# Attention of a second block: one score product for two heads, probabilities from a second, turned product that subtracts the maximum by extra rows, and a closing norm on other engines

**Profiler page.** How to read it: one execution, slowest core, us unless ns; L and a number is a source line. 1 busy time by engine, 2 the same in 40 slices (tenths; PEclk the granted TensorE clock), 3 DMA queues, 4 the chain that set the end, 5 groups by cost and what they waited for, 6 DMA issues and landing times.

```text
span 1528.9 us, 25914 instructions
## 1 busy us (share of the span) xinstructions
PE 1372.1 (90%) x9365; PEld 1090.1 (71%) x9365; DVE 866.8 (57%) x2296; ACT 803.0 (53%) x1266; POOL 692.0 (45%) x856
## 2 busy tenths in 40 slices
PE   5898999999999999999999978898979888888867
PEld 3666777777777777777777767676767677767655
DVE  3766647548548457466556454647384746465551
ACT  3556655756746746656657526362535444453611
POOL 2788767758658758668768510101010101010110
PEclk9999999999999999999999989998999998999988
DMA  8654426325425534345263275856665747474510
GB/s 252 109 112 76 92 29 98 84 30 98 98 41 79 103 55 72 84 76 98 37 117 85 29 161 84 180 89 137 93 154 73 160 62 166 56 158 79 69 42 14
DMA packets 102537, 142.56 MB, mean 93 GB/s; under 512 B 22114, under 2 KB 49906, under 8 KB 102402
## 3 DMA queue, kind: packets, MB, share of 16 engines
q1 hardware_dynamic: 102402, 140.82, 49.6%
HBM read 98.27 MB, written 41.98 MB: 92 GB/s over the span
## 4 chain that ended last, share of the span: by engine, by line
PE 56%; DVE 18%; ACT 12%; POOL 7%; issue 3%; DMA 2%; SPq 1%; DVEq 0%; ACTq 0%; POOLq 0%
PE dense L589 15%; PE dense L569 13%; PE turned L669 9%; DVE shifted L1082 5%; PE pv L684 5%; PE score L657 4%; POOL shifted L472 3%; PE score L703 3%; ACT hidden L853 2%; PE turned L712 2%; POOL bias L465 2%; ACT L853 2%; DVE stats L968 2%; ACT L888 2%; DVE x_norm L978 2%
## 5 line engine op out<-in xcount | busy, mean ns | idle before, releaser
L1082 DVE CUSTOM_DVE_ANT_0 shifted<-score,bias 128x512 f32<-128x512 f32 x512 | 332.7, 687 | 258.4 <-PE score L657 156.8
L472 POOL TENSOR_SCALAR shifted<-shifted,row_max 128x512 f32<-128x512 f32 x512 | 358.3, 712 | 222.1 <-DVE row_max L1082 219.9
L872 ACT ACTIVATE probs<-turned 128x512 f32<-128x512 f32 x512 | 278.1, 596 | 213.3 <-PE turned L669 211.7
L669 PE MATMUL turned<-ident,shifted 128*128 128x128 f32 x2048 | 269.7, 274 | 7.5 <-POOL shifted L472 6.8
L669 PEld LDWEIGHTS turned<-ident,shifted 128*128 128x128 f32 x2048 | 233.3, 141 | 56.5 <-issue 26.7
L589 PE MATMUL dense<-w_down,hidden 128*128 128x256 f32 x1024 | 247.0, 385 | 12.1 <-ACT hidden L853 12.1
L465 POOL TENSOR_SCALAR bias<-dist,scale 128x1024 f32<-128x1024 f32 x192 | 218.4, 1138 | 21.0 <-DMA down_bias<-in_L_cond_b 21.0
L657 PE MATMUL score<-k_rows,q_rows 65*128 65x512 f32 x512 | 205.3, 456 | 23.6 <-DVE row_max L1082 10.5
L589 PEld LDWEIGHTS dense<-w_down,hidden 128*128 128x128 f32 x1024 | 185.6, 191 | 51.1 <-issue 16.3
L569 PE MATMUL dense<-feat_m,w_up 128*128 128x512 f32 x768 | 192.7, 404 | 8.4 <-DVE feat_m L1046 6.1
L888 ACT ACTIVATE probs<-turned 128x512 f32<-128x512 f32 x128 | 76.4, 597 | 202.8 <-PE turned L712 202.4
(11 more groups left out here) (114 smaller groups left out, 1556.6 us busy)
## 6 DMA issues: line engine op xcount, KB each, us to landing
q_rows<-qk_halves SPq DMA_DIRECT2D x256, 128.0 KB
k_rows<-qk_halves SPq DMA_DIRECT2D x256, 128.0 KB
qk_halves<-qk_high SPq DMA_DIRECT2D x64, 256.0 KB, 3.0
qk_halves<-qk_low SPq DMA_DIRECT2D x64, 256.0 KB, 3.0
x_in_t<-in_x SPq DMA_DIRECT2D x8, 512.0 KB, 3.6
x_res<-in_x SPq DMA_DIRECT2D x8, 512.0 KB, 8.3
x_mid<-x_norm SPq DMA_DIRECT2D x8, 512.0 KB, 3.5
x_in_t<-x_mid SPq DMA_DIRECT2D x8, 512.0 KB, 9.1
```

What stands on the lines that cost most here:

```text
L472: ins = pool.tensor_scalar(shifted[:, u % 3, i, :], shifted[:, u % 3, i, :], -1.0, row_max[:, t % 6:t % 6 + 1], ALU.mult, ALU.add)
L669: mm = pe.transpose(turned_bank[z % 2][:, HALF * kk + P * i:HALF * kk + P * i + P], shifted[:, u % 3, i, P * kt:P * kt + P], ident[:, :])
L872: act.activation(probs[:, u % RING, 2 * pair:2 * pair + 2, :], turned_bank[z % 2][:, :].rearrange("p (a c) -> p a c", a=2), ACT.Exp)\
L1082: dve.tensor_tensor_reduce(shifted[:, u % 3, i, :], score_bank[t % 2], bias[:, u % 2, i, :], 1.0, 3.0e38, ALU.add, ALU.min, row_max[:, t % ...
```

**Starting point.**

- time before, median of 3 runs: 1526.17 us (1525.14 to 1526.41)
- the profiled execution: 1530.74 us, its span 1528.9 us
- busy over the span: TensorE 1372.1 us (90%), VectorE 866.8 (57%), ScalarE 803.0 (53%), GpSimd 692.0 (45%)
- TensorE busy, 400 to 600 us (first block): 192.56 us of 200, granted clock 1.00
- TensorE busy, 1000 to 1100, 1100 to 1200, 1200 to 1300, 1300 to 1400 us (second block): 90.04, 85.45, 88.23, 89.59 us of 100 each, granted clock 0.93, 0.95, 0.91, 0.97
- the last 129 us: TensorE 93.74 us busy, granted clock 0.86
- busy share of the 16 DMA engines, 1000 to 1400 us: 0.60 to 0.68

**Reference program.**

```python
def _attention(x, node_mask, qkv_w, proj_w, proj_b):          # second block
    q, k, v = heads(x @ qkv_w)                                 # (8, 16, 512, 16)
    scores = einsum('bhnd,bhmd->bhnm', q, k) * D ** (-0.5)
    scores = where(mask, scores, -inf)
    out = einsum('bhnm,bhmd->bhnd', softmax(scores), v)
    return merge(out) @ proj_w + proj_b

x = _L0_cond_ref(x, ...)                                       # first block: LN, attention with bias, LN, MLP
x = x + gate_msa * modulate(layernorm(_attention(x, ...)), shift_msa, scale_msa)
x = x + gate_mlp * modulate(layernorm(_mlp(x, ...)), shift_mlp, scale_mlp)
```

**Patch.** It acts on the second block where only the last 128 keys count. One product makes the scores of two heads: the rows of q for both heads lie under each other (48 each, since the fourth term is left out), and k has zeros in the rows of the other head. VectorE takes the maxima of both heads in one reduce, splits them into halves, TensorE turns these, and ScalarE's queue copies them as four rows under q. A second product with k and q exchanged then gives scores minus maximum with the keys on partitions, from which ScalarE takes the exponential. The subtraction and the four transposes of a head are gone. The norm that closes a batch goes to ScalarE (scale and offset) and GpSimd (multiply and add); the branches, the residual and the modulation rows have two buffers. A turn has 12 steps with three places each for dense pieces. The first block uses the new row layout, with three terms. The diff, cut to its core:

```diff
+    TERMS = ((0, 0), (0, 1), (1, 0))
+    HROWS = len(TERMS) * HD
+    MASK_AT = 2 * HROWS
+    KROWS = MASK_AT + 1
     UNITS = 2 * H
...
+    PEAK_AT = KROWS
...
-             11: [("up", 6), ("up", 7)], 13: [("down", 0)], 14: [("down", 1)], 16: [("down", 2)], 18: [("down", 3)]}
-    HEAD_STEPS = H + 3
-    HEADS_DOWN = {12: (0, 6), 13: (6, 12), 14: (12, 17), 15: (17, 21), 16: (21, 25), 17: (25, 28), 18: (28, 32)}
-    HEADS_NORM = {0: ("norm", 1, range(2)), 1: ("norm", 1, range(2, TT)), 3: ("stats", 0),
-                  5: ("norm", 0, range(2)), 6: ("norm", 0, range(2, TT))}
+    HEADS = {0: [("v", 3), ("t3", 0), ("t3", 1)], 1: [("t1", 0), ("t1", 1)], 2: [("wout", 0), ("wout", 1)],
+             3: [("wout", 2), ("wout", 3), ("qk", 0)], 5: [("qk", 1)],
+             6: [("qk", 2)], 7: [("t2", 0), ("t2", 1)], 8: [("qk", 3)],
+             10: [("up", 0), ("up", 1), ("up", 2), ("up", 3)], 13: [("up", 4), ("up", 5), ("up", 6), ("up", 7)],
+             19: [("down", 0)], 23: [("down", 1)], 28: [("down", 2)], 35: [("down", 3)]}
+    HEAD_STEPS = H // 2 + 4
+    HEADS_DOWN = {16: (0, 4), 17: (4, 6), 19: (6, 9), 20: (9, 11), 22: (11, 14), 23: (14, 16), 25: (16, 19),
+                  26: (19, 21), 28: (21, 24), 29: (24, 25), 31: (25, 28), 34: (28, 29), 35: (29, 32)}
 
     ANY = {0: [("v", 0), ("v", 1)], 1: [("t3", 0), ("t3", 1)], 2: [("v", 2), ("v", 3)], 3: [("t1", 0), ("t1", 1)],
...
+        pair_scores = score[:, :, :].rearrange("p a b -> p (a b)").rearrange("p (t a k) -> p t a k", t=TT, a=2)
...
         x_res = sb("x_res", [P, TT, D])
...
         branch = dist[:, 0:2, :].rearrange("p a (c n) -> p (a c) n", n=D)
...
+        res_rows = [shifted_rows(1), x_res[:, :, :]]
+        mods = [shifted_rows(0), mod]
+        branches = [branch, shifted_rows(2)]
...
-        q_rows = sb("q_rows", [KROWS + 1, 2, HG, L], F32R)
-        k_rows = sb("k_rows", [KROWS + 1, 2, HG, L], F32R)
...
-                if g == 2:
...
-                if m > 0 or g > 1:
+                few = short(m) and (m > B or g > 1)
+                if few:
+                    sp.wait_ge(s["turned_ready"], TILES * m + TILES // G * (g - 1))
+                elif m > 0 or g > 1:
                     sp.wait_ge(s["scores_ready"], TILES * m + TILES // G * (g - 1))
+                keys = slice(L - P, L) if few else slice(0, L)
                 loaded = s[f"group{g % 2}_loaded"]
                 rows = slice(HG * HD * g, HG * HD * (g + 1))
-                for r in range(4):
-                    sp.dma_start(q_rows[HD * r:HD * r + HD, g % 2, :, :].bitcast(F32),
-                                 qk_halves[m, r // 2, 0, rows, :].rearrange("(h e) n -> e h n", e=HD))\
-                        .then_inc(loaded, 16)
-                    sp.dma_start(k_rows[HD * r:HD * r + HD, g % 2, :, :].bitcast(F32),
-                                 qk_halves[m, r % 2, 1, rows, :].rearrange("(h e) n -> e h n", e=HD))\
-                        .then_inc(loaded, 16)
-                sp.dma_start(k_rows[KROWS:KROWS + 1, g % 2, :, :].bitcast(F32),
-                             mask_neg[KROWS:KROWS + 1, :].bitcast(F32).unsqueeze(1).broadcast_to([1, HG, L]))\
-                    .then_inc(loaded, 16)
+                for a in range(2):
+                    for r, (x, y) in enumerate(TERMS):
+                        at = slice(HROWS * a + HD * r, HROWS * a + HD * r + HD)
+                        sp.dma_start(q_rows[at, g % 2, :, :].bitcast(F32),
+                                     qk_halves[m, x, 0, rows, :].rearrange("(h a e) n -> a e h n", a=2, e=HD)[a])\
+                            .then_inc(loaded, 16)
+                        sp.dma_start(k_rows[at, g % 2, :, a, keys].bitcast(F32),
+                                     qk_halves[m, y, 1, rows, keys].rearrange("(h a e) n -> a e h n", a=2, e=HD)[a])\
+                            .then_inc(loaded, 16)
...
+                sp.wait_ge(s["ones_set"], 2)
...
+            def short_turn(n):
+                sp.wait_ge(s["halves_stored1"], 64 * n + 64)
+                sp.sem_inc(s["base_free"], 1)
...
+                if n == B:
+                    sp.wait_ge(s["turned_ready"], TILES * B)
+                if n == B + 1:
+                    sp.wait_ge(s["y_ready"], B)
+                load_res(n)
+                load_mod(n)
+                load_group(n, 2)
+                load_group(n, 3)
...
+                if n + 1 < N:
+                    next_mask(n + 1)
+                    load_group(n + 1, 0)
+                    load_group(n + 1, 1)
...
+                pool.wait_ge(s["ones_set"], 2)
                 pool.wait_ge(s["dist_loaded"], 32)
...
 
+            def norm_offset(m):
+                pool.tensor_scalar(minus_mean[:, :], mean_var[:, 1, :, 0], -1.0, 0.0, ALU.mult, ALU.add)\
+                    .then_inc(s["mean_minus"], 1)
+                pool.wait_ge(s["mean_minus"], m - B + 1)
+                pool.tensor_tensor(norm_shift[:, :], minus_mean[:, :], rstd[:, 1, :], ALU.mult)\
+                    .then_inc(s["norm_shift_ready"], 1)
+                pool.wait_ge(s["norm_shift_ready"], m - B + 1)
+            def finish_y(m):
+                pool.wait_ge(s["normed"], m - B + 1)
+                pool.tensor_tensor(x_norm[:, :, :], x_norm[:, :, :],
+                                   mod_of(m)[:, 2:3, :].broadcast_to([P, TT, D]), ALU.mult).then_inc(s["y_scaled"], 1)
+                pool.wait_ge(s["y_scaled"], m - B + 1)
+                pool.tensor_tensor(x_norm[:, :, :], x_norm[:, :, :], res_of(m)[:, :, :], ALU.add)\
+                    .then_inc(s["y_done"], 1)
+                pool.wait_ge(s["y_done"], m - B + 1)
...
-            def head_scores_of(n, h):
-                g, j = h // HG, h % HG
-                if j == 0:
+            def pair_scores_of(n, q):
+                g, pair = q // 2, q % 2
+                if pair == 0:
                     rows_loaded(n, g)
-                pe.wait_ge(s["scores_used"], TILES * n + TT * h)
+                if q > 0 or n > B:
+                    pe.wait_ge(s["peaks_ready"], H // 2 * (n - B) + q)
+                else:
+                    pe.wait_ge(s["scores_used"], TILES * B)
                 for t in range(TT):
                     mm = pe.matmul(score[:, t // 2, HALF * (t % 2):HALF * (t % 2) + HALF],
-                                   q_rows[:, g % 2, j, P * t:P * t + P], k_rows[:, g % 2, j, L - HALF:L],
-                                   start=True, stop=True)
-                mm.then_inc(s["scores_ready"], TT)
-            def turn_head(n, h):
-                pe.wait_ge(s["scores_used"], TILES * n + TT * h + TT)
-                pe.wait_ge(s["probs_ready"], TILES * n + (TT * (h - 1) if n > B or h > 0 else 0))
-                for t in range(TT):
-                    mm = pe.transpose(turned_bank[h % 2][:, P * t:P * t + P],
-                                      shifted[:, h % 3, 0, P * t:P * t + P], ident[:, :])
-                mm.then_inc(s["turned_ready"], TT)
+                                   q_rows[0:KROWS, g % 2, pair, P * t:P * t + P],
+                                   k_rows[0:KROWS, g % 2, pair, :, L - P:L], start=True, stop=True)
+                mm.then_inc(s["scores_ready"], 2 * TT)
+            def turn_peaks(n, q):
+                pe.wait_ge(s["split_ready"], H // 2 * (n - B) + q + 1)
+                pe.transpose(score_bank[0][0:4 * TT, 0:P], split_peak[:, :].bitcast(F32), ident[:, :])\
+                    .then_inc(s["peak_turned"], 1)
+            def turned_scores_of(n, q):
+                g, pair = q // 2, q % 2
+                pe.wait_ge(s["peaks_loaded"], 16 * (H // 2 * (n - B) + q + 1))
+                for a in range(2):
+                    h = 2 * q + a
+                    pe.wait_ge(s["probs_ready"], TILES * n + (TT * (h - 1) if n > B or h > 0 else 0))
+                    pe.matmul(turned_bank[a][:, :], k_rows[:, g % 2, pair, a, L - P:L], q_rows[:, g % 2, pair, :],
+                              start=True, stop=True).then_inc(s["turned_ready"], TT)
 
             def attend_heads(n, g):
                 if g == 0:
@@ -759,23 +907,32 @@
                 pe.wait_ge(s["ada_step"], 3)
                 pe.wait_ge(s["flag_step"], 1)
                 pe.wait_ge(s["value_ones"], 1)
-                pe.wait_ge(s["ones_set"], 1)
+                pe.wait_ge(s["ones_set"], 2)
+                pe.wait_ge(s["row_ones"], 64)
 
             def turn(n):
-                if n >= B and not chosen["any"]:
-                    for k in range(HEAD_STEPS):
-                        if k < H:
-                            head_scores_of(n, k)
-                        if 1 <= k <= H:
-                            turn_head(n, k - 1)
-                        if k >= 5 and (k - 5) % HG == 0:
-                            attend_heads(n, (k - 5) // HG)
-                        if k >= 6 and (k - 6) % HG == 0:
-                            heads_to_tokens(n, (k - 6) // HG)
-                        for piece, m in pieces(HEADS, k, n):
```

(198 more changed lines are left out.)

122 lines of the change are left out of this document (79 added, 43 removed).

**Forecast.** TensorE was taken to set the time in the second block. 1526 - 86 (its work) + 48 (chain 32, loads 16) - 20 (waits saved) + 5 (memset) = 1473 us; predicted 1470 us, range 1432 to 1515.

**After the run.** The edit cost 1.4% of the run time.

The kernel takes 1548.52 us (median of 4 runs, 1546.27 to 1550.17), beside 1526.29 us for the kernel before in the same comparison: a ratio of 1.014, 95% interval 1.0117 to 1.0163. It became slower by 22 us, where 56 us less were forecast. The profiled execution took 1548.39 us, its span 1546.4 us.

The account below looks back on a forecast made before the run.

Parts of the forecast that it names:

- the chain from the scores to the free bank: Second block: scores, maximum, turn and copy back to the free score bank, some 2.8 us, showing about 0.5 us a pair, 32 us.
- the loads: Next group's loads start only once the second product has read the rows: 1 us lost, twice in each of eight batches, 16 us.
- the grouped order: Second block: the new order was to save some 20 us of the waits of the kernel before.
- its work shrinks by 86 us: TensorE, second block: cheaper scores, turned products and maxima take off about 1.35 us for two heads, 64 times.
- The strongest way to be slower that was named: Each pair stands still for the maxima's DMA trip: 3 us more for 64 pairs, about 1630 us; slower overall 0.12.
- The closing norm leaves VectorE: Second block: VectorE also loses the closing norm, and its wait should not grow in total.
- The opening costs 5 us: Opening of the kernel: the larger memset was to cost 5 us.

**Why the prediction was wrong.**

The main cause of the measured outcome: the change took work from TensorE in the second block (47.9 us less busy) and put more waiting in its place (58.9 us more idle), and nearly all of that waiting comes from what lies around the new products and not from them. This is shown by three edits that leave the new attention as it is: GpSimd's closing multiply and add of a batch moved behind its next addition, a group of heads loaded in 4 transfers and not 13, and the transfer queue reordered at the opening and at the start of the second block. With all three the kernel took 1461.2 us, 87 us less than the change as made (1548.5) and 4.3% less than the kernel before, and TensorE was idle for 98.2 us of the second block, against 159.8 with the change and 101.0 before. Each of the three edits alone gave 21.1, 32.2 and 21.6 us.

The sum forecast was 1473 us, 75.5 less than measured. In the profiled executions the smaller saving of busy time is 38 us of this, and the additional waiting is 31 (58.9 us, where 28 were forecast: 32 for the chain from the scores to the free bank and 16 for the loads, less 20 that the grouped order was to save). The block's later start is 2, and the rest is the profiled execution of the kernel before, which was itself 4 us above the median. That 1461 us with the three edits is near the forecast is in part luck: 65 us of busy time are saved there and not 86, and TensorE is idle for 2.8 us less than before, where 28 more were forecast.

Point by point:

- *TensorE sets the time in the second block, and its work shrinks by 86 us.* The first half holds. The size failed: its busy time fell by 47.9 us (543.0 to 495.2). First, the new products were priced too low. By busy time divided by count, the scores, transposes and maxima of two heads fell from 2.88 to 1.83 us over the whole block, 67 us in all and not 86: a turned product shows 0.38 us, where the 0.25 us of an up product of the MLP was taken, and the maxima's transpose 0.31 and not 0.2. Second, the other products did not stay as they were: together they took 6 us more, the down products alone 150.7 us and not 138.0. Third, the price itself was read too high. The busy times of TensorE's groups add up to 621 us in a block in which it was busy 543, and to 560 us of 495 after, so the groups overlap, and a saving of 61 us in their sum is 48 us on the engine. With the three edits the same 2472 products take 477.8 us, 17 us less, 8 of them in the down products. The granted clock of the block is then 0.94 and not 0.90, but no run shows the clock to be the cause. With the three edits and VectorE's norm put behind the maxima, the clock is 0.90 again and the products take 483.7 us.
- *VectorE's wait falls in its share, and the new chain from the scores to the free bank shows 0.5 us for two heads (32 us).* It came out better than forecast. The kernel before waited 52.4 us for VectorE to subtract the maximum; that wait is gone, and the new ones for the maxima and the bank are 6.5 us. Another 12.1 us show before the products with the values, which wait for the exponential. The strongest way to be slower that was named, a trip of the maxima over the DMA queues that shows for two heads each time, did not happen: no wait for it is among TensorE's in the second block.
- *The loads of the next group cost 1 us twice a turn (16 us).* The mechanism was right and the size half of what was measured, 31.8 us. The forecast priced the landing (3 to 9 us) and left out that the queue needs 0.47 us to issue each of 13 transfers, 6.3 us in a row, after the last product has let go of the rows. With 4 transfers a group the wait disappeared and the kernel took 1516.3 us.
- *The closing norm leaves VectorE, and the grouped order saves 20 us of waits.* This is the step that failed most: a wait of 60.1 us was given no term. The first norm of a batch stays on VectorE, and the new order puts it, with the statistics, the halves of the transposed attention and features and of q and k, into the first steps of a turn, in which TensorE has few scores to do: from 1212 to 1220 us in one turn VectorE was busy 7.67 of 8 us and TensorE 1.53. What left VectorE went to GpSimd and ran just there: four mean subtractions took 5.3 us instead of 1.7, so 3.7 of those 7.67 us are VectorE held up. TensorE's wait before the MLP's transposes rose from 7.6 to 60.1 us. With GpSimd's part later it was 34.0 us and the kernel took 1527.4 us. What is left comes from the order of VectorE's work. This is read from the timeline, and two other orders bear it out only in part: each took most of the wait from before these transposes, and it came back before the transpose of the maxima.
- *The opening costs 5 us, for a larger memset.* 8.8 us were measured, and the memset is not the reason: TensorE waited 12.7 us for four rows of ones, needed only in the second block, whose transfers stand last in the queue. With that wait moved the first product started at 40.65 us and not 52.26. The second turn of the second block was not looked at either: weights and an output store queued ahead of a mask and of rows made it 82.0 us long, and it took 72.0 with these behind. The two moves together gave 21.6 us.

The Trainium skill, page "SBUF — State Buffer", section "Who interferes with whom", has the rule behind the slow subtractions: "A DVE instruction with two SBUF inputs contends with a GpSimd instruction that reads SBUF", and, in "SBUF: two separate sides", whichever starts first keeps the shared ports for its whole instruction. The traces agree: a subtraction with two inputs from SBUF took up to 2.56 us beside GpSimd's multiply and add of 2.4 us each, and 0.48 us when these were moved.

**What to carry to other kernels.**

When work moves to an idle engine, ask what runs beside it there: an engine that is busy for half of the block can be full in the one stretch that another waits on, and the place in the turn has a price of its own. Count the transfers of a buffer that is refilled on demand, not only their bytes: 13 issues at 0.47 us were 6.3 us, and the same bytes in 4 transfers gave back 32 us. When work is priced by the busy times of groups, check their sum against the engine's busy time: here it was 14% higher. When a wait is moved by reordering, look for it at the next instruction that needs the same engine. Here one product placed ahead of the MLP's transposes, and later VectorE's norm placed behind the maxima, only changed the line of the wait, and the kernel became 14 and 38 us slower.

**What the runs showed of the hardware.**

A small operation of VectorE is not spared by GpSimd. In the kernel with the three edits a copy of 8 elements a partition took 2.23 us beside a GpSimd addition, 0.17 us elsewhere, while the reduction from PSUM beside GpSimd's multiply just before it kept its 1.22 us:

```profile
1173.00 2.39 POOL L635 TENSOR_TENSOR x_norm<-x_norm,shifted 128x1024 f32<-128x1024 f32 x1
...
1174.43 1.22 DVE L1335 TENSOR_REDUCE row_max<-score 128x8 f32<-128x1024 f32 x1
...
1175.47 2.41 POOL L638 TENSOR_TENSOR x_norm<-x_norm,shifted 128x1024 f32<-128x1024 f32 x1
...
1175.68 2.23 DVE L1340 CAST split_peak<-row_max 128x8 fp32r<-128x8 f32 x1
```

TensorE can come out of a wait at the lower of its two clock levels, 1.2 GHz (0.50 in these rows; 2.4 GHz is 1.00). In the kernel as changed, a wait of 6.97 us ended at 1220.5 us; the stretch from 1220 to 1226 us has a granted clock of 0.60, part of it at either level, and the next one 1.00:

```profile
1212.00:1220.00 8.00, 1.53 (x8) 0.92 (x6) 7.67 (x10) 0.90 (x2) 5.04 (x3) 0.87 0.39 145
1220.00:1226.00 6.00, 5.50 (x22) 4.80 (x23) 3.73 (x9) 2.05 (x4) 2.39 (x1) 0.60 0.19 71
1226.00:1232.00 6.00, 6.00 (x29) 4.59 (x28) 2.20 (x5) 3.79 (x5) 0.00 (x0) 1.00 0.78 247
```

With the three edits a wait of 3.30 us, which ended at 1168.41 us, still had a stretch at 0.50 behind it:

```profile
1168.00:1174.00 6.00, 5.59 (x20) 4.94 (x21) 3.58 (x8) 1.99 (x4) 3.39 (x2) 0.50 0.53 197
```

After a wait of 1.45 us in the kernel as changed, before the score product of a new group at 1186.91 us, the clock stayed at 1.00. What the lower level costs over the block was not measured apart from the waits.
